# Moving the deviation, scaling and integer steps of a quantised linear layer from VectorE to ScalarE

## What was changed

ScalarE takes the deviations (x minus the mean), the scaling by a factor of the token together with the addition of ROUND, and the subtraction of ROUND that gives the integers. VectorE takes the largest magnitude of the deviations and multiplies it by 1/std afterwards, and clamps both ends in one instruction between ScalarE's two steps. VectorE's sums and statistics of batch b + 1 (`front`) stand at the head of its loop for batch b, where before they stood ahead of the last step; in TensorE's text products(b + 2) stands at the end of the loop for batch b, where before products(b + 1) stood at its head.

```diff
@@ -1999,6 +1999,7 @@
         self.norm = Norm(ph, "ln", EPS_X)
         self.wf = ph.sb("w", [P, KC, D])
         self.ident16, self.ones = ph.sb("ident16", [P, P], BF16), ph.sb("ones", [P, P])
+        self.add_round, self.less_round = ph.sb("add_round", [P, 1]), ph.sb("less_round", [P, 1])
         self.s_w, self.s_c = ph.sem("weights"), ph.sem("constants")
 
     def load_weights(self, sp):
@@ -2007,6 +2008,8 @@
 
     def constants(self, pool):
         self.nc.gpsimd.memset(self.ones[:, :], 1.0).then_inc(self.s_c, 1)
+        self.nc.gpsimd.memset(self.add_round[:, :], ROUND).then_inc(self.s_c, 1)
+        self.nc.gpsimd.memset(self.less_round[:, :], -ROUND).then_inc(self.s_c, 1)
         self.nc.gpsimd.tensor_copy(self.ident16[:, :], self.k.ident[:, :]).then_inc(self.s_c, 1)
 
     def power(self, pool, b):
@@ -2025,12 +2028,13 @@
         y_bank, t_bank = [bank(f"y{j}", F32) for j in range(2)], [bank(f"t{c}", BF16) for c in range(KC)]
         wi = ph.sb("wi", [P, KC, D], BF16)
         wsum, wscale, winv = ph.sb("wsum", [P, 1]), ph.sb("wscale", [P, 1]), ph.sb("winv", [P, 1])
-        xn, q = ph.two("xn", [P, TB, D]), ph.two("q", [P, TB, D])
+        dev, q = ph.two("dev", [P, TB, D]), ph.two("q", [P, TB, D])
         a, inv, factor = ph.two("a", [P, TB]), ph.two("inv", [P, TB]), ph.two("factor", [P, TB])
+        minus_mean, big, by = ph.two("minus_mean", [P, TB]), ph.two("big", [P, TB]), ph.two("by", [P, TB])
         qi, qT = ph.two("qi", [P, TB, D], BF16), ph.two("qT", [P, KC, N], BF16)
         s_ws, s_wp = ph.sem("weight_steps"), ph.sem("weight_sum")
-        s_xn, s_a, s_ae, s_inv, s_fac, s_q = (ph.pair(x) for x in ("xn", "amax", "amax_eps", "inverse", "factor", "quant_steps"))
-        s_round = ph.pair("rounded")
+        s_mm, s_dev, s_a, s_ae, s_inv, s_fac = (ph.pair(x) for x in ("minus_mean", "deviation", "amax", "amax_eps", "inverse", "factor"))
+        s_big, s_by, s_q, s_round = (ph.pair(x) for x in ("largest", "scale", "quant_steps", "rounded"))
         s_qi, s_t, s_qT, s_y, s_x, s_st = (ph.pair(x) for x in ("quantised", "turned", "qT", "product", "x_updated", "stored"))
         WSTEPS = 7
         @block.gpsimd
@@ -2045,7 +2049,7 @@
             pe.wait_ge(*core["maxima"])
             pe.wait_ge(attn_out.s_w, attn_out.w_all)
             attn_out.products(pe, 0)
-            pe.wait_ge(s_c, 2)
+            pe.wait_ge(s_c, 4)
 
             pe.wait_ge(s_ws, 1)
             nc.tensor.matmul(y_bank[0][:, 0:1], ones[:, :], wsum[:, :], start=True, stop=True).then_inc(s_wp, 1)
@@ -2053,8 +2057,6 @@
             pe.wait_ge(*core["quads"])
             pe.sem_inc(k.left, 1)
             for it, par, b, first, left in unrolled(pe):
-                if left and not first:
-                    attn_out.products(pe, b + 1)
                 pe.wait_ge(s_qi[par], it + 1)
 
                 pe.wait_ge(*before(s_qT, it, par, KC))
@@ -2071,16 +2073,38 @@
                         last = nc.tensor.matmul(y_bank[i // 2][:, (i % 2) * D:(i % 2 + 1) * D], qT[par][:, c, i * P:(i + 1) * P], wi[:, c, :],
                                                 start=(c == 0), stop=(c == KC - 1))
                 last.then_inc(s_y[par], 1)
+                if left == 2:
+                    attn_out.products(pe, b + 2)
 
         @block.scalar
         def _(act):
+            def deviations(b, it, par):
+
+                act.wait_ge(s_mm[par], it + 1)
+                act.wait_ge(s_q[par], it * TB)
+                for i in range(TB):
+                    xi = k.x[:, ds(b * TB + i, 1), :].rearrange("p a d -> p (a d)")
+                    nc.scalar.activation(dev[par][:, i, :], xi, ACT.Identity, bias=minus_mean[par][:, i:i + 1]).then_inc(s_dev[par], 1)
+
             def store(b, it, par):
                 act.wait_ge(s_x[par], it * TB + TB)
                 act.dma_start(result[ds(b, 1)].rearrange("b (i p) d -> p (b i) d", p=P), k.x[:, ds(b * TB, TB), :]).then_inc(s_st[par], 16)
 
             act.wait_ge(k.cleared, k.joins)
             act.sem_inc(k.left, 1)
+            act.wait_ge(s_c, 4)
+            deviations(0, 0, 0)
             for it, par, b, first, left in unrolled(act):
+                act.wait_ge(s_by[par], it + 1)
+                act.wait_ge(s_qi[par], it)
+                for i in range(TB):
+                    nc.scalar.activation(q[par][:, i, :], dev[par][:, i, :], ACT.Identity, bias=self.add_round[:, :],
+                                         scale=by[par][:, i:i + 1]).then_inc(s_q[par], 1)
+                if left:
+                    deviations(b + 1, *after(it, par))
+                act.wait_ge(s_round[par], it + 1)
+                act.wait_ge(s_t[par], it)
+                nc.scalar.activation(qi[par][:, :, :], q[par][:, :, :], ACT.Identity, bias=self.less_round[:, :]).then_inc(s_qi[par], 1)
                 if not first:
                     store(b - 1, *prior(it, par))
                 act.wait_ge(s_t[par], it + 1)
@@ -2113,9 +2137,16 @@
                                                    scalar=factor[par][:, i:i + 1], in1=xi, op0=ALU.mult, op1=ALU.add).then_inc(s_x[par], 1)
 
             src = lambda b: (lambda i: k.x[:, ds(b * TB + i, 1), :].rearrange("p a d -> p (a d)"))
-            attn_out.sums(dve, 0)
-            wait_apart(ph, dve, attn_out.s_x[0], TB)
-            norm.statistics(dve, 0, 0, src(0))
+
+            def front(b, it, par):
+
+                attn_out.sums(dve, b)
+                wait_apart(ph, dve, attn_out.s_x[par], it * TB + TB)
+                norm.statistics(dve, par, it, src(b))
+                dve.wait_ge(s_dev[par], it * TB)
+                nc.vector.tensor_scalar(minus_mean[par][:, :], norm.mv[par][:, :, 0], -1.0, None, ALU.mult).then_inc(s_mm[par], 1)
+
+            front(0, 0, 0)
             dve.wait_ge(s_wp, 1)
             step(nc.vector.tensor_scalar(wscale[:, :], y_bank[0][:, 0:1], 1.0 / (D * D), 1e-8, ALU.mult, ALU.add))
             step(nc.vector.reciprocal(winv[:, :], wscale[:, :]))
@@ -2125,30 +2156,26 @@
             step(nc.vector.tensor_scalar(wscale[:, :], wscale[:, :], 1.0 / 127.0, None, ALU.mult))
             assert n[0] == WSTEPS
             for it, par, b, first, left in unrolled(dve):
-                norm.apply(dve, par, it, src(b), lambda i: xn[par][:, i, :], s_xn[par])
-                dve.wait_ge(s_xn[par], it * TB + TB)
-                nc.vector.tensor_reduce(a[par][:, :], xn[par][:, :, :], AX.X, ALU.max, apply_absolute_value=True).then_inc(s_a[par], 1)
+                if left:
+                    front(b + 1, *after(it, par))
+                dve.wait_ge(s_dev[par], it * TB + TB)
+                nc.vector.tensor_reduce(big[par][:, :], dev[par][:, :, :], AX.X, ALU.max, apply_absolute_value=True).then_inc(s_big[par], 1)
+                dve.wait_ge(s_big[par], it + 1)
+                dve.wait_ge(norm.s_rstd[par], it + 1)
+                nc.vector.tensor_tensor(a[par][:, :], big[par][:, :], norm.rstd[par][:, :], ALU.mult).then_inc(s_a[par], 1)
                 dve.wait_ge(s_a[par], it + 1)
                 nc.vector.tensor_scalar_add(a[par][:, :], a[par][:, :], 1e-8).then_inc(s_ae[par], 1)
                 dve.wait_ge(s_ae[par], it + 1)
                 nc.vector.reciprocal(inv[par][:, :], a[par][:, :]).then_inc(s_inv[par], 1)
                 nc.vector.tensor_scalar(factor[par][:, :], a[par][:, :], wscale[:, :], None, ALU.mult).then_inc(s_fac[par], 1)
                 dve.wait_ge(s_inv[par], it + 1)
-                for i in range(TB):
-                    nc.vector.tensor_scalar(q[par][:, i, :], xn[par][:, i, :], inv[par][:, i:i + 1], 127.0, ALU.mult, ALU.mult).then_inc(s_q[par], 1)
-
-                dve.wait_ge(s_q[par], it * TB + TB)
-                nc.vector.tensor_scalar(q[par][:, :, :], q[par][:, :, :], ROUND, ROUND + 127.0, ALU.add, ALU.min).then_inc(s_round[par], 1)
+                dve.wait_ge(s_q[par], it * TB)
+                nc.vector.scalar_tensor_tensor(out=by[par][:, :], in0=inv[par][:, :], scalar=127.0, in1=norm.rstd[par][:, :],
+                                               op0=ALU.mult, op1=ALU.mult).then_inc(s_by[par], 1)
                 if not first:
                     update(*prior(it, par), b - 1)
-                if left:
-                    nit, npar = after(it, par)
-                    attn_out.sums(dve, b + 1)
-                    wait_apart(ph, dve, attn_out.s_x[npar], nit * TB + TB)
-                    norm.statistics(dve, npar, nit, src(b + 1))
-                dve.wait_ge(s_round[par], it + 1)
-                dve.wait_ge(s_t[par], it)
-                nc.vector.tensor_scalar(qi[par][:, :, :], q[par][:, :, :], ROUND, -128.0, ALU.subtract, ALU.max).then_inc(s_qi[par], 1)
+                dve.wait_ge(s_q[par], it * TB + TB)
+                nc.vector.tensor_scalar(q[par][:, :, :], q[par][:, :, :], ROUND + 127.0, ROUND - 128.0, ALU.min, ALU.max).then_inc(s_round[par], 1)
             update(B // 2 - 1, 1, B - 1)
 
 
```

## The program it belongs to

```python
    x = x + _L1_xattn_ref(_layernorm(x, axis=-1), ctx_1024, ctx_1024, L1_xattn_W_Q, L1_xattn_b_Q, L1_xattn_W_K, L1_xattn_b_K, L1_xattn_W_V, L1_xattn_b_V, L1_xattn_W_O, L1_xattn_b_O)
    x = x + _L1_ffn_ref(_layernorm(x, axis=-1), L1_ffn_weight)
...
    def _L1_ffn_ref(x, weight):
        EPS = 1e-08
        w_scale = jnp.mean(jnp.abs(weight)) + EPS
        u = weight / w_scale
        w_quant = u + jax.lax.stop_gradient(jnp.clip(jnp.round(u), -1.0, 1.0) - u)
        a_scale = jnp.max(jnp.abs(x), axis=-1, keepdims=True) + EPS
        z = jnp.clip(x / a_scale * 127.0, -128.0, 127.0)
        a_quant = z + jax.lax.stop_gradient(jnp.round(z) - z)
        y = jnp.einsum('bsi,oi->bso', a_quant, w_quant)
        y = y * (w_scale * a_scale / 127.0)
        return y
```

## The kernel as it stood

| what | before |
| --- | --- |
| time, median of 3 runs (us) | 2735.41 (2729.00 to 2736.53) |
| the profiled execution's own time (us) | 2729.00 |
| span of the profile (us) | 2727.3 |
| busy over the span (us): PE, DVE, ACT, POOL | 2288.6, 1523.8, 1245.9, 737.8 |
| stretch 2630 to 2642 us (us busy of 12): PE, DVE, ACT, POOL | 6.23, 10.64, 1.09, 2.66 |
| stretch 2655 to 2668 us (us busy of 13): PE, DVE, ACT, POOL | 7.74, 10.37, 1.08, 1.39 |

### One profiled run, no edit

How to read it: one execution, slowest core, us unless ns; L and a number is a source line. 1 busy time by engine, 2 the same in 40 slices (tenths; PEclk the granted TensorE clock), 3 DMA queues, 4 the chain that set the end, 5 groups by cost and what they waited for, 6 DMA issues and landing times. The chain is left out here.

```text
span 2727.3 us, 44615 instructions
## 1 busy us (share of the span) xinstructions
PE 2288.6 (84%) x12404; PEld 1204.1 (44%) x12453; DVE 1523.8 (56%) x4210; ACT 1245.9 (46%) x1912; POOL 737.8 (27%) x898
## 2 busy tenths in 40 slices
PE   7968989968679999999719999389996969999965
PEld 3423434445423333334609999256664512222233
DVE  6756667715467776774500000346644568878857
ACT  4635555515526665665103333123323737767720
POOL 4541212213443232221140000354442522212220
PEclk9968999989879999999859999699998969999987
DMA  3456565434764554433645454210003775646331
GB/s 127 154 157 138 127 158 124 118 102 154 250 143 95 132 123 112 116 99 111 216 160 190 173 186 161 75 36 0 0 0 101 249 168 111 149 101 138 106 103 50
DMA packets 222554, 341.87 MB, mean 125 GB/s; under 512 B 44460, under 2 KB 144300, under 8 KB 214188
## 3 DMA queue, kind: packets, MB, share of 16 engines
q1 hardware_dynamic: 187604, 267.89, 36.3%
q10 hardware_dynamic: 31704, 63.58, 7.4%
q0 software_dynamic: 3072, 8.39, 1.0%
HBM read 226.03 MB, written 111.81 MB: 124 GB/s over the span
## 5 line engine op out<-in xcount | busy, mean ns | idle before, releaser
L1102 ACT ACTIVATE core_probs<-core_t 128x1024 f32<-128x1024 f32 (+3 forms) x768 | 684.9, 915 | 434.5 <-PE core_t L1024 188.5
L982 PE MATMUL core_s<-core_ks,core_qs 96*128 96x512 bf16 (+3 forms) x1536 | 513.7, 374 | 114.5 <-DMA core_ks<-qk_split 61.5
L1021 PE MATMUL core_t<-core_qs,core_ks 99*128 99x512 bf16 (+3 forms) x1536 | 484.8, 361 | 32.6 <-DMA core_qs<-core_maxrow 28.5
L1166 DVE CUSTOM_DVE_ANT_0 core_scratch<-core_s,core_add_q 128x512 f32<-128x512 f32 x512 | 341.8, 690 | 159.8 <-PE core_s L982 134.2
L982 PEld LDWEIGHTS core_s<-core_ks,core_qs 96*128 96x128 bf16 x1536 | 147.0, 99 | 545.2 <-DVE core_rowmax L1166 241.6
L1008 PE MATMUL core_o<-core_probs,core_vs 128*32 128x512 f32 (+3 forms) x3072 | 371.2, 555 | 1.0 <-ACT core_probs L1102 0.9
L1169 DVE TENSOR_REDUCE core_rowmax<-core_s 128x1 f32<-128x512 f32 x512 | 325.5, 683 | 70.3 <-PE core_s L982 62.7
L1166 DVE CUSTOM_DVE_ANT_0 core_scratch<-core_s,core_ahead_q 128x128 f32<-128x128 f32 (+3 forms) x512 | 236.8, 487 | 116.2 <-PE core_s L982 100.8
L893 POOL CAST core_maxpart<-core_rowmax 128x16 bf16<-128x16 f32 x96 | 18.8, 196 | 871.2 <-issue 384.8
L1021 PEld LDWEIGHTS core_t<-core_qs,core_ks 99*128 99x128 bf16 x1536 | 147.8, 99 | 159.9 <-issue 36.9
L1744 DVE TENSOR_TENSOR moe_y<-moe_bank,moe_b 128x256 f32<-128x256 f32 x39 | 16.6, 425 | 323.2 <-PE moe_bank L1685 323.2
(11 more groups left out here) (223 smaller groups left out, 3184.2 us busy)
## 6 DMA issues: line engine op xcount, KB each, us to landing
moe_w1t<-in_moe_w ACTq DMA_DIRECT2D x39, 1024.0 KB, 4.9
qk_split<-proj_parts SPq DMA_DIRECT2D x96, 384.0 KB, 2.7
v_heads<-proj_v SPq DMA_DIRECT2D x24, 1024.0 KB, 5.1
core_vs<-v_heads SPq DMA_DIRECT2D x24, 1024.0 KB, 10.7
core_over<-attn_recips SPq DMA_DIRECT2D x96, 256.0 KB
attn_turned<-core_turned SPq DMA_DIRECT2D x96, 256.0 KB, 8.3
core_qs<-qk_split SPq DMA_DIRECT2D x42, 384.0 KB, 5.3
core_ks<-qk_split SPq DMA_DIRECT2D x42, 384.0 KB, 8.0
```

What stands on the lines that cost most here:

```text
L982: nc.tensor.matmul(s_bank[slot_of(u) % RING_BANKS][:, 0:n], qs[par][0:SROWS, h, i * P:(i + 1) * P], ks[par][0:SROWS, h, 0:n], start=True, ...
L1021: last = nc.tensor.matmul(out, ks[par][0:MROWS, h, kt * P:(kt + 1) * P], qs[par][0:MROWS, h, c0:N], start=True, stop=not masked)
L1102: nc.scalar.activation(probs[s % 2][:, 2 * pair:2 * pair + 2, c0:N], t_bank[pair][:, :, c0:N], ACT.Exp, scale=scale).then_inc(s_exp[pair], 1)
L1166: nc.vector.tensor_tensor_reduce(out=scratch[slot_of(u) % RING_BANKS][:, 0:n], in0=bank[:, 0:n], in1=add, scale=1.0, scalar=-3.0e38, op0=A ...
```

## On the chip

New time over old: 1.0145, so slower.

| what | before | after |
| --- | --- | --- |
| time, median (us) | 2734.01 | 2772.44 (2770.91 to 2775.76) |
| ratio to before, 95% interval | | 1.0145 (1.0127 to 1.0162) |
| span of the profile (us) | 2727.3 | 2771.0 |
| last stage, from its first output products to the end (us) | 116.96 | 156.36 |

What follows compares the result with a forecast made beforehand. The prediction took the last stage's loop over the engines as the bound: 5.6 us more a round (18.3 for 12.7), six rounds, 34 us, first and last batch under 1 us each, clock 0 to 5 us; forecast 2770 us, range 2757 to 2781.

Steps and rivals of the forecast that it cites:

- TensorE's order is the same before and after: Last stage: products(b + 2) behind y(b) equals products(b + 1) ahead of the next turn, so output products still follow the previous batch's quantising.
- the sum is made of rounds, six of them with 5.6 us more each: Last stage, products(2) to y(6): each of six rounds takes 18.3 us for 12.7, together 34 us more.
- The maximum and small steps: VectorE, last stage: the maximum with its small steps adds 1.7 us a round, three further small steps about 0.5 us.
- ScalarE's pieces: ScalarE, last stage, each round: four scaling pieces add 1.2 us, four deviations 1.2 us; the integers take about 1.0 for 0.70.
- The 0.7 us for operands and handoffs: Last stage, each round: operands per token and handoffs between engines add an estimated 0.7 us.
- the deviations ahead of the integers: ScalarE, last stage: four deviations queued ahead of the integers add 1.2 us to each round.
- VectorE's removed work: VectorE, last stage: the 3 us of removed work come off a stretch that becomes idle time.
- a lower TensorE clock: TensorE, last stage: idling longer, it may run its 5 us at a lower clock, adding 0 to 5 us in all.
- the first batch changes by under 1 us: Last stage, first batch: its time changes by under 1 us.
- the last batch changes by under 1 us beside its round: Last stage, last batch: under 1 us of change, because its update no longer waits behind VectorE's other work.
- The way to the other side: Last stage: deviations and maximum overlap the output-products wait; VectorE sets 9 to 11 us a round, kernel near 2720 us; faster 0.04.

## Review

### Why the prediction was right

It forecast 2770 us (2757 to 2781), slower; the kernel took 2772.44 us, for 2734.01 before, a ratio of 1.0145 (1.0127 to 1.0162).

The main cause is the order on VectorE. Its sums of batch b + 1 wait for TensorE's output products, TensorE comes to those only behind the product of batch b - 1, and the changed program put the maximum and the scale of batch b behind these sums. So the quantisation, which had run on VectorE while TensorE worked, came to lie between one set of output products and the next: a round from last sum to last sum took 18.63 us instead of 12.69. The proof is a pair of kernels. With that order alone put into the kernel before, and nothing on ScalarE, it took 2764.57 us, a ratio of 1.0126 (1.0109 to 1.0143) and 18.88 us a round. With the changed kernel left as it is but for TensorE's output products, issued ahead of the turn of the integers instead of behind the product, it took 2710.50 us, a ratio of 0.9933 (0.9917 to 0.9950) and 9.12 us a round.

Point by point:

- That TensorE's order is the same before and after, although the source says "two ahead": right, TensorE's instructions stand in the same order in both traces. The Trainium skill says in "TensorE: Matmul & The Clock Gate", section "Step-by-step: what each phase is for", that matmuls stay in program order and only weight loads are pulled ahead. The traces agree: before the turn TensorE stood idle for 9.87 us in a typical round of the changed kernel, and had before for 3.7 to 4.1 us, waiting for the integers.
- That the sum is made of rounds, six of them with 5.6 us more each: right in kind, slightly low in size. The five rounds from the third batch's sums to the eighth's grew by 5.94 us each, 29.7 in all, and the stretch behind them 5.8.
- The maximum and small steps, 2.2 us: measured 2674.17 - 2672.11 = 2.06 us from the start of the maximum to the start of the scaling.
- ScalarE's pieces: mis-sized. The scaling was put at 1.2 us and takes 1.99 until the deviations start; these, also put at 1.2, hold the integers up for another 1.59; the integers were put at 1.0 and take 1.13. That is 1.31 us more than was put for the three. The 0.7 us for operands and handoffs, an estimate that named no row, was to cover it and was 0.6 us short. The prices of the pieces came from four pieces without operands per token. The trace shows the operands: a piece of 128x256 without any, read from PSUM, took 384 ns on average in other stages; from SBUF it took 493 with a bias per token (the deviations) and 589 with bias and scale (the scaling).
- That the deviations ahead of the integers add their full 1.2 us: wrong in what they cost, and with it a missing term. They stand in the chain for 1.59 us, but the clamp on VectorE, for which the prediction had no term, runs at the same time. With the deviations behind the copy of the turned integers the kernel took 2760.64 us, a ratio of 1.0110 (1.0090 to 1.0131); the way from the scaling to the integers was only 0.75 us shorter, because ScalarE then waited for the clamp, and the round took 17.72 instead of 18.63 us. So of the 1.59 us they cost 0.75.
- That VectorE's removed work comes off a stretch that becomes idle: right. In the five rounds VectorE waited 51.0 us for output products, up to 9.5 us at a time, where in the five rounds before no such wait was longer than 1.25 us.
- That a lower TensorE clock adds 0 to 5 us: it added nothing that shows in the sum. The granted clock over 2655 to 2690 us fell from 0.77 to 0.66 of full speed, both a mix of 1.2 and 2.4 GHz, with TensorE idle for 9.87 us before each turn instead of 3.7 to 4.1. The turns took 1.03 us in each round, where they had taken 0.62 in three and 0.96 in two of the five rounds before; but the output products took 4.87 us on average over the same batches, against 5.18. Over five rounds that is 1.4 us more in the turns and 1.6 us less in the output products. Why the products came out shorter, no run here shows.
- That the first batch changes by under 1 us: low. From VectorE's first sums to the third batch's it took 26.4 us for 24.9, 1.5 us more.
- That the last batch changes by under 1 us beside its round: right. The stretch from the eighth batch's last sums to the end grew by 5.8 us: the part up to the seventh batch's product with the ternary weights, which belongs to the sixth round, by 6.5 us, while the rest, which is the last batch, got 0.7 us shorter.
- The way to the other side, that deviations and maximum overlap the wait for the output products after all, with a pace of 9 to 11 us and about 2720 us: not what this program does, but what the loop gives once the output products are really issued ahead, at 9.12 us a round and 2710.50 us for the kernel.

Handing the work to ScalarE was worth next to nothing in this order: 18.63 us a round for 18.88 with all of it left on VectorE, and from VectorE's first sums to the end 146.4 us for 145.8. The intervals of the two kernels' ratios overlap. Where VectorE was not held by TensorE, the same split ran below the kernel before: with the sums and statistics behind the clamp, and the deviations behind the copy, the kernel took 2717.92 us, a ratio of 0.9969 (0.9958 to 0.9979). I did not run either of those orders with the work left on VectorE, so how much of that gain is the split's and how much the order's stays open.

### What to carry to other kernels

When one engine's wait is moved ahead of other work in its program, follow what the awaited engine itself needs: if it comes to that work only after results that stand behind the wait, everything between enters the loop, and taking work off the engine hardly helps. Count how many batches such a loop carries: a loop of 18.6 us took one batch a turn in the changed kernel, and one of 18.4 us took two when TensorE issued the output products one step earlier, 9.1 us a batch. "Two ahead" in the source is to be checked on the order of instructions of the engine, not on the index in the call.

### What the runs showed of the hardware

The price of operands on ScalarE was more than I had put in. In the group view of the changed kernel's last stage (busy us, mean ns):

```profile
L2101 ACT ACTIVATE bit_q<-bit_dev,bit_add_round,bit_by 128x256 f32<-128x256 f32 x32 | 16.6, 589 | 77.5 <-DVE bit_by L2173 77.5
L2087 ACT ACTIVATE bit_dev<-x_res,bit_minus_mean 128x256 f32<-128x256 f32 x32 | 13.5, 493 | 13.1 <-DVE bit_minus_mean L2147 13.1
L2107 ACT ACTIVATE bit_qi<-bit_q,bit_less_round 128x1024 bf16<-128x1024 f32 x8 | 9.1, 1134 | 2.4 <-DVE bit_q L2178 2.4
```

In other stages a 128x256 piece without such operands, read from PSUM, took 384 ns. The scale per token, on top of the bias, added 589 - 493 = 96 ns. The 493 - 384 = 109 ns of the bias hold the change from PSUM to SBUF as well, which no run separates. Four pieces back to back took 2.07 us with both operands, where one instruction over all 1024 columns with one of them took 1.13. The Trainium skill, "ScalarE: Activation LUTs", section "What ACT_TABLE_LOAD costs", gives about 93 ns for each such pointer operand. The 96 ns agree with that.
